# Two causal attentions of a decoder layer: scores by whole groups of four heads over eight accumulator banks, turns and contexts in a new order, turned copies handed out by a list

**Trace summary.** One profiled execution on the slowest core, in us unless ns is written; L12 is line 12 of the kernel. 1 busy time (PEld: TensorE's weight loads), 2 busy tenths in 40 slices (PEclk: granted clock), 3 DMA queues, 4 the chain that ended last, 5 costly groups with the idle time before them and its releaser, 6 DMA issues. The chain is left out here.

```text
span 787.2 us, 16514 instructions; the slowest of 8 cores (777.2 to 787.2 us)
## 1 busy us (share of the span) xinstructions
PE 691.0 (88%) x6804; PEld 520.3 (66%) x6804; DVE 444.2 (56%) x947; ACT 323.3 (41%) x719; POOL 186.2 (24%) x189
## 2 busy tenths in 40 slices
PE   3868988888898888899995889999999988788998
PEld 2648777676876677688784456556556974545765
DVE  0759775986859678653554666666563243222111
ACT  2743552235433453222321666665664223432221
POOL 1013004510343004522241133333331012121211
PEclk9979999999999999987998899999999995858999
DMA  6060020202011020716102900000000692000800
GB/s 208 7 211 2 2 109 1 109 3 97 13 42 69 3 83 25 227 38 175 57 1 84 279 0 2 1 2 1 1 2 1 209 339 118 1 0 9 289 3 7
DMA packets 11162, 55.71 MB, mean 71 GB/s; under 512 B 2576, under 2 KB 4240, under 8 KB 6864
## 3 DMA queue, kind: packets, MB, share of 16 engines
q1 hardware_dynamic: 10944, 54.39, 20.9%
q10 hardware_dynamic: 144, 0.26, 0.2%
HBM read 54.46 MB, written 0.13 MB: 69 GB/s over the span
## 5 line engine op out<-in xcount | busy, mean ns | idle before, releaser
L1159 DVE SCALAR_TENSOR_TENSOR dn_ct<-dn_raw,dn_cw,dn_ct 128x256 f32<-128x256 f32 x192 | 88.5, 529 | 1.9 <-ACT dn_ct L988 1.7
L1645 POOL TENSOR_SCALAR mla_prob<-mla_prob,mla_rec 128x1601 f32<-128x1601 f32 x32 | 51.4, 1605 | 120.4 <-DVE mla_rec L1717 120.4
L709 PE MATMUL bank<-xnT,dn_w 128*128 128x256 f32 x256 | 68.6, 423 | 5.8 <-DMA dn_w<-in_dn_w 3.3
L1693 DVE TENSOR_REDUCE mla_nh<-bank 128x1 f32<-128x800 f32 x64 | 60.6, 987 | 11.4 <-PE bank L1575 11.2
L709 PEld LDWEIGHTS bank<-xnT,dn_w 128*128 128x128 f32 x256 | 52.6, 213 | 16.0 <-DMA dn_w<-in_dn_w 3.5
L1575 PE MATMUL bank<-mla_rot,mla_q 64*128 64x400 f32 (+1 forms) x256 | 56.4, 548 | 2.2 <-DVE mla_q L1563 1.6
L977 ACT ACTIVATE dn_raw<-bank 128x512 f32<-128x512 f32 x32 | 18.8, 595 | 90.2 <-PE bank L709 77.4
L1669 ACT ACTIVATE mla_prob<-bank,mla_nm 128x800 f32<-128x800 f32 x32 | 29.7, 929 | 56.8 <-DVE mla_nm L1696 56.8
L1609 PE MATMUL bank<-mla_PT,mla_kv 128*64 128x256 f32 (+1 forms) x416 | 51.1, 386 | 2.0 <-ACT mla_cT L1657 2.0
L1591 PE MATMUL bank<-ident,mla_prob 128*128 128x128 f32 x384 | 48.0, 273 | 2.2 <-DVE mla_PT L1706 2.2
L1591 PEld LDWEIGHTS bank<-ident,mla_prob 128*128 128x128 f32 x384 | 44.3, 144 | 3.5 <-DVE mla_PT L1706 3.2
(11 more groups left out here) (278 smaller groups left out, 1408.9 us busy)
## 6 DMA issues: line engine op xcount, KB each, us to landing
moe_ring<-in_m_w SPq DMA_DIRECT2D x16, 1152.0 KB, 16.3
dn_w<-in_dn_w SPq DMA_DIRECT2D x4, 2048.0 KB, 9.5
dn_wz<-in_dn_wz SPq DMA_DIRECT2D x4, 1024.0 KB, 7.4
dn_wo<-in_dn_wo SPq DMA_DIRECT2D x4, 1024.0 KB, 6.2
fold_square<-in_mla_square SPq DMA_DIRECT2D x4, 768.0 KB, 5.6
fold_wide<-in_mla_wide SPq DMA_DIRECT2D x4, 640.0 KB, 4.1
fold_low<-in_mla_low SPq DMA_DIRECT2D x1, 1536.0 KB, 6.6
ffn_gate<-in_f_gate SPq DMA_DIRECT2D x1, 1024.0 KB, 6.6
```

Source lines behind the costliest of these rows:

```text
L709: last = nc.tensor.matmul(m.bank[:, bank, SEQ * a:SEQ * a + SEQ], w[:, k, 2 * hf + a, HW * ch:HW * ch + HW], m.xnT[:, k, :], start=(k == 0 ...
L1159: t.scalar_tensor_tensor(out=ct[s][:, ch, j], in0=raw[:, ch, j, i:i + SEQ], scalar=cw[s][:, j, ch, i:i + 1], in1=ct[s][:, ch, j], op0=ALU. ...
L1645: self.nc.gpsimd.tensor_scalar(self.prob[:, u % 2, :], self.prob[:, u % 2, :], self.rec[:, u % 2:u % 2 + 1], 1.0, ALU.mult, ALU.mult).then ...
L1693: nc.vector.tensor_reduce(self.nh[:, u % 2, half:half + 1], m.bank[:, 2 * half:2 * half + 2, 0:width], mybir.AxisListType.XY, ALU.max, neg ...
```

**Starting point.**

- median of 3 runs: 790.54 us (789.94 to 808.54)
- execution that the profile shows, span of its slowest core (core 3): 787.2 us
- spans of the eight cores: 777.2 to 787.2 us
- granted TensorE clock, mean of each core: 0.924 to 0.936
- first attention, from the first score to the last output product: 644.29 to 674.2 us
- second attention, the same: 680.56 to 710.02 us
- experts and end: 710.1 to 787.2 us

**Reference program.**

```python
x = x + _L1_attn_ref(_layernorm(x), Wq, Wk, Wv, Wp)        # 16 heads of 16, 4 key heads, T = 256
x = x + _L1_xattn_ref(_layernorm(x), ctx_512, Wq, Wkv_expand, Wout)   # 16 heads of 16, keys from the context
x = x + _L1_ffn_ref(_layernorm(x), ...)                    # 64 experts, top 8

# _L1_attn_ref, after Q, K, V and the rotary positions
scores = jnp.einsum('bkgtd,bksd->bkgts', Qg, K) * scale
causal = jnp.tril(jnp.ones((T, T), dtype=bool))
scores = jnp.where(causal, scores, jnp.finfo(scores.dtype).min)
attn = jax.nn.softmax(scores, axis=-1)
out = jnp.einsum('bkgts,bksd->bkgtd', attn, V)
out = out.reshape(B, N_Q_HEAD, T, HEAD_SIZE).transpose(0, 2, 1, 3).reshape(B, T, N_Q_HEAD * HEAD_SIZE)
return out @ Wp.T

# _L1_xattn_ref, after qh, kh and vh
scores = jnp.einsum('bhqd,bhkd->bhqk', qh, kh) * inv_sqrt_d
scores = jnp.where(causal, scores, jnp.finfo(scores.dtype).min)
attn = jax.nn.softmax(scores, axis=-1)
out = jnp.einsum('bhqk,bhkd->bhqd', attn, vh)
out = out.transpose(0, 2, 1, 3).reshape(b, sq, H)
return out @ Wout.T
```

**Patch.** Scores are issued by whole groups of four heads. Group 1 writes banks 4 to 7 and the other groups banks 0 to 3, so that groups 0 and 1 are issued without a wait between them (`a = 0` waits for the second half of the rotated keys before group 1), group 2 waits for the masks of group 0 and group 3 for those of group 2. TensorE then issues turns 0 and 1, the scores of group 3, and from there turn, contexts, turn, outputs, with no scores between them. ScalarE copies turned units 2 and 4 and VectorE the other six, where each had four. ScalarE does the exponentials of units 0 to 4 first, then the copies between those of the rest. VectorE masks six heads before its first reciprocal, and takes the second half of the rotated keys after the first four masks instead of before them.

```diff
--- before.py
+++ after.py
@@ -1886,18 +1886,23 @@
                                          start=True, stop=True)
         last.then_inc(self.s_ck, 1)
 
-    def score(self, pe, a, h):
-        g, r = h // GH, h % GH
-        if h >= 4:
-            pe.wait_ge(self.s_nm, G * GH * a + h - 3)
-        part = slice(32 * r, 32 * r + 32)
-        self.nc.tensor.matmul(self.m.bank[:, r, 0:SEQ], self.qT[part, g, :], self.kT(a)[part, g, :],
-                              start=True, stop=True).then_inc(self.s_sc, 1)
+    def score_columns(self, h):
+        return self.m.bank[:, h % GH + (GH if h // GH == 1 else 0), 0:SEQ]
+
+    def scores(self, pe, a, g):
+        if g == 1 and not a:
+            pe.wait_ge(self.s_kk, 3)
+        if g >= 2:
+            pe.wait_ge(self.s_nm, G * GH * a + GH * (1, 3)[g - 2])
+        for r in range(GH):
+            part = slice(32 * r, 32 * r + 32)
+            self.nc.tensor.matmul(self.score_columns(GH * g + r), self.qT[part, g, :], self.kT(a)[part, g, :],
+                                  start=True, stop=True).then_inc(self.s_sc, 1)
 
     def turn(self, pe, a, j):
         pe.wait_ge(self.s_pn, UNITS_A * a + j + 1)
         if j >= 2:
-            pe.wait_ge((self.s_pa, self.s_pd)[j % 2], G * a + j // 2)
+            self.wait_turned(pe, a, j - 2)
         for c in range(C):
             for i in range(2):
                 last = self.nc.tensor.transpose(self.m.bank[:, 4 + j % 2, P * (2 * c + i):P * (2 * c + i) + P],
@@ -1906,8 +1911,8 @@
 
     def contexts(self, pe, a, g):
         n = G * a + g
-        pe.wait_ge(self.s_pa, n + 1)
-        pe.wait_ge(self.s_pd, n + 1)
+        self.wait_turned(pe, a, 2 * g)
+        self.wait_turned(pe, a, 2 * g + 1)
         if g:
             pe.wait_ge(self.s_ot, n)
         for c in range(C):
@@ -1931,19 +1936,17 @@
         else:
             pe.wait_ge(self.s_kk, 2)
             pe.wait_ge(self.s_vc, 1)
-        for h in range(4):
-            self.score(pe, a, h)
-        for j in range(UNITS_A):
-            if j == 2 and not a:
-                pe.wait_ge(self.s_kk, 3)
-            if j < UNITS_A - 2:
-                self.score(pe, a, 4 + 2 * j)
-                self.score(pe, a, 5 + 2 * j)
-            self.turn(pe, a, j)
-            if j >= 2 and j % 2 == 0:
-                self.contexts(pe, a, j // 2 - 1)
-            if j >= 3 and j % 2:
-                self.outputs(pe, a, (j - 3) // 2)
+        self.scores(pe, a, 0)
+        self.scores(pe, a, 1)
+        self.scores(pe, a, 2)
+        self.turn(pe, a, 0)
+        self.turn(pe, a, 1)
+        self.scores(pe, a, 3)
+        for g in range(1, G):
+            self.turn(pe, a, 2 * g)
+            self.contexts(pe, a, g - 1)
+            self.turn(pe, a, 2 * g + 1)
+            self.outputs(pe, a, g - 1)
         self.contexts(pe, a, G - 1)
         self.outputs(pe, a, G - 1)
 
@@ -1977,6 +1980,15 @@
             last = self.nc.scalar.activation(self.S[:, h, :], self.S[:, h, :], ACT.Exp, bias=self.nm[:, h:h + 1], scale=-1.0,
                                              accum_out=self.tot[:, h:h + 1])
         last.then_inc(self.s_ex, 1)
+
+    SCALAR_TURNS = [2, 4]
+    VECTOR_TURNS = [0, 1, 3, 5, 6, 7]
+
+    def wait_turned(self, eng, a, j):
+        if j in self.SCALAR_TURNS:
+            eng.wait_ge(self.s_pa, len(self.SCALAR_TURNS) * a + self.SCALAR_TURNS.index(j) + 1)
+        else:
+            eng.wait_ge(self.s_pd, len(self.VECTOR_TURNS) * a + self.VECTOR_TURNS.index(j) + 1)
 
     def turned(self, a, j):
 
@@ -1996,13 +2008,15 @@
         self.nc.scalar.activation(self.OT[:, g, :], self.m.bank[:, 6, 0:P], ACT.Copy).then_inc(self.s_ot, 1)
 
     def scalar_softmax(self, act, a):
-        for j in range(UNITS_A):
+        for j in range(5):
             self.exponentials(act, a, j)
-            if j >= 2 and j % 2 == 0:
-                self.scalar_turned(act, a, j - 2)
-            if j >= 5 and j % 2:
-                self.scalar_contexts(act, a, (j - 5) // 2)
-        self.scalar_turned(act, a, UNITS_A - 2)
+        self.scalar_turned(act, a, 2)
+        self.scalar_contexts(act, a, 0)
+        self.exponentials(act, a, 5)
+        self.exponentials(act, a, 6)
+        self.scalar_turned(act, a, 4)
+        self.scalar_contexts(act, a, 1)
+        self.exponentials(act, a, 7)
         self.scalar_contexts(act, a, 2)
         self.scalar_contexts(act, a, 3)
 
@@ -2027,7 +2041,7 @@
     def masked(self, dve, a, h):
 
         dve.wait_ge(self.s_sc, G * GH * a + h + 1)
-        self.nc.vector.tensor_tensor_reduce(out=self.S[:, h, :], in0=self.m.bank[:, h % GH, 0:SEQ], in1=self.mask[:],
+        self.nc.vector.tensor_tensor_reduce(out=self.S[:, h, :], in0=self.score_columns(h), in1=self.mask[:],
                                             scale=-self.SCALE, scalar=3.0e38, op0=ALU.add, op1=ALU.min,
                                             accum_out=self.nm[:, h:h + 1]).then_inc(self.s_nm, 1)
 
@@ -2046,16 +2060,26 @@
     def vector_softmax(self, dve, a):
         if not a:
             dve.wait_ge(self.mask_loaded, 16)
-        for j in range(UNITS_A):
-            self.masked(dve, a, 2 * j)
-            self.masked(dve, a, 2 * j + 1)
-            if j >= 1:
-                self.reciprocals(dve, a, j - 1)
-            if j >= 4 and j % 2 == 0:
-                self.vector_turned(dve, a, j - 3)
-        self.reciprocals(dve, a, UNITS_A - 1)
-        self.vector_turned(dve, a, UNITS_A - 3)
-        self.vector_turned(dve, a, UNITS_A - 1)
+        for h in range(GH):
+            self.masked(dve, a, h)
+        if not a:
+            self.vector_keys(dve, 2)
+        for h in range(GH, GH + 2):
+            self.masked(dve, a, h)
+        for j in range(5):
+            self.reciprocals(dve, a, j)
+            self.masked(dve, a, GH + 2 + 2 * j)
+            self.masked(dve, a, GH + 3 + 2 * j)
+            if j == 2:
+                self.vector_turned(dve, a, 0)
+            if j >= 3:
+                self.vector_turned(dve, a, (1, 3)[j - 3])
+        self.reciprocals(dve, a, 5)
+        self.reciprocals(dve, a, 6)
+        self.vector_turned(dve, a, 5)
+        self.reciprocals(dve, a, 7)
+        self.vector_turned(dve, a, 6)
+        self.vector_turned(dve, a, 7)
 
     def add(self, dve, a):
         dve.wait_ge(self.s_y, a + 1)
@@ -2377,7 +2401,6 @@
             atts.vector_keys(dve, 0)
             atts.vector_queries(dve)
             atts.vector_keys(dve, 1)
-            atts.vector_keys(dve, 2)
             for a, use in ((0, OWN5), (1, OWN6)):
                 atts.vector_softmax(dve, a)
                 atts.add(dve, a)
```

**Forecast.** TensorE's order at half clock was taken to set the two attentions' length. Savings of 9 us (clock low) or 17 (clock back) gave a middle of 14.5, hence 776 us, between 768 and 784.

**Outcome.** Change in run time: -2.7%.

The changed kernel takes 768.32 us (765.28 to 769.25) against 790.24 us, a ratio of 0.9726 with an interval of 0.9694 to 0.9757: 21.9 us less.

The account below looks back on a forecast made before the run.

Parts of the forecast that it names:

- the order at 9 us: Both attentions with the clock low: 5 us saved in the second (to 24.5 us) and 4 in the first, none hidden.
- a return of the clock from the middle on: Attentions: the clock rises mid-attention, each ends near 20 us and the sum saved is 17; held a little likelier than not.
- a run of turns and contexts without scores: TensorE's order from the middle of an attention on; before, the clock rose only behind such a run, ending the second attention.
- TensorE's work: One attention at half clock: 1.4 and 2.8 for scores, 8 turns and 4 contexts of 1.1, outputs 4 to 5; about 22 us.
- 2.5 us of waits and tail: Second attention: waiting for first probabilities and the tail, put at 2 us, with the attention walked out at 24.5 us.
- a middle between two sums: Saving taken as 14.5 us, between 9 with the clock low and 17 if the clock rises; it gives 776 us.
- The saving of 4: First attention: 4 us less, as masks 4 and 5, first reciprocal and first turn now stand behind the late keys.
- the sum of 17: Both attentions: 17 us saved in all if the clock rises from the middle on and an attention ends near 20.
- The experts: The experts' stretch: they keep their work; no saving was forecast there.
- The way to the other side: Attentions: later first turn and VectorE copies leave TensorE waiting, each as long or 2 us longer, 794 us; slower had 0.02.

**Why the prediction was right in its direction and range, and short by 7.7 us.**

**The main cause.** TensorE's order gave most of the gain. With the scores of four heads issued together, over the same four banks and with every other engine's stream untouched, the kernel took 775.8 us, 14.8 us less than the 790.6 measured beside it (11 to 23 by the interval), out of 21.9 us for the whole change. On a core with nearly the same mean granted clock (0.62 against 0.59; low for 17.1 of 22.6 us against 23.9 of 29.0) the second attention then took 22.6 us instead of 29.0. Two things are in that: four heads take 1.24 us at half clock where two took 1.22, so that all score steps of the attention together take 4.4 us in place of 7.9 (lengths of their rows in the trace, added up); and TensorE no longer waits at the output product (2.6 us in an attention, 0.4 after) for a ScalarE copy that stood behind exponentials of scores that TensorE itself had issued late. The Trainium skill, page "TensorE: Matmul & The Clock Gate", section "Part 3: Packing small matmuls — row/col tiling", states that products on different row groups of the array run at the same time. The trace agrees: the four heads of a group stand on different rows, and four at half clock cost what two do.

**The clock** gave less than the order. The prediction had put the order at 9 us (24.5 us for the second attention and a saving of 4 in the first, all at half clock) and a return of the clock from the middle on at 8 more (20 us for the second attention). The return came: in the second attention of the slowest core the clock was back 8.4 us in, where the kernel before had it low for 24 us, and the mean rose from 0.59 to 0.90. The reason that was forecast for it, a run of turns and contexts without scores, is not shown: in that attention the clock rose 1.1 us after the last scores had ended, with one turn between, and in the first attention of the same core 6.6 us after them. So the forecast of the return was right in part by luck. What the clock is worth is read from cores that run the same program with the fall at different moments, all second attentions of the changed order (in the rows: the stretch, its length, the busy time of TensorE, its weight loads, VectorE, ScalarE and GpSimd, the granted clock, and two of DMA):

```profile
666.26:682.90 16.64, 11.50 (x136) 7.52 (x136) 10.51 (x46) 10.04 (x38) 7.43 (x16) 1.00 0.00 1
```

```profile
656.30:674.60 18.30, 13.97 (x135) 9.13 (x136) 10.46 (x46) 10.22 (x38) 7.40 (x16) 0.81 0.00 1
```

```profile
663.70:682.90 19.20, 15.22 (x136) 10.18 (x136) 10.46 (x46) 10.26 (x38) 7.43 (x16) 0.73 0.00 0
```

These three read 16.6 us at a clock of 1.00, 18.3 at 0.81 and 19.2 at 0.73 (the third is of a run whose edit lies in the first attention only). That is about 1 us for each tenth of the clock. Carried on to 0.59 it gives an estimate of 20.5 us for the new order at the old clock. So of the 11.5 us that the second attention lost, some 8.5 are the order and 3 the clock. For the first, with 21.8 us at 0.69 and 18.7 at 1.00, the same step gives about 22.8 at the old clock, so 6.6 us of 7.6 are the order. Both are estimates by a straight line.

They price the clock in the new order. In the old order it is dearer, as two second attentions of one run show, in which the kernel before had five products of no use ahead of its first turn:

```profile
673.10:700.30 27.20, 22.80 (x146) 13.89 (x146) 9.43 (x44) 11.58 (x40) 7.45 (x16) 0.69 0.00 1
678.80:704.10 25.30, 20.23 (x146) 12.71 (x146) 9.43 (x44) 11.59 (x40) 7.45 (x16) 0.80 0.00 1
```

That is 1.7 us for each tenth. At that price the rise from 0.59 to 0.90 is worth an estimate of 5 us, and the order has the other 6 of the 11.5. So the shares depend on which of the two is counted first: 6 to 8.5 us for the order and 3 to 5 for the clock in the second attention, and in both attentions together 12 to 15 for the order, where 9 were forecast, and 4 to 7 for the clock, where 8 were forecast.

**The step that missed** is TensorE's work. The prediction added it up to 22 us from single rows, for an attention wholly at half clock, and put 2.5 us of waits and tail on top. With the groups alone, at a mean clock of 0.62, TensorE was busy for 18.4 us and the attention took 22.6. Three things are in the difference of the work: a group of four was taken at 1.4 us and measured 1.24; the last six steps ran almost wholly at full clock and took 4.2 us, where 1.1 each give 6.6; and the steps overlap, so that their lengths from first to last add up to 19.9 us, about 1 us more than TensorE was busy. The waits missed the other way: 4.2 us there and 4.65 in the changed kernel, and not 2.5.

**The number** 776 was a middle between two sums, 9 us with the clock low and 17 with the clock back. The clock came back, and the attentions gave 19.1 us. So of the 7.7 us some 2.5 come from the middle (14.5 in place of 17), 2.1 from the attentions and 1.5 from the experts; of the rest 0.3 is that the kernel before measured 790.2 in place of 790.5, and what is left lies outside these stretches, where no run here places it.

**The first attention** was forecast to gain less than the second, because the late half of the keys now stands behind four masks. It gained 7.6 us against 11.5, so the order of the two was right. The saving of 4 was for half clock throughout; the estimate above gives the order 6 to 6.6 us there, and the sum of 17 left 7.5 for this attention with the clock back. The late keys make a hole of 2.8 us between the first two groups of scores, in which the clock falls. That hole is the cause of the fall: with six products of no use in that hole the clock held at 1.00 and the first attention took 18.7 us instead of 21.8, but the kernel's time stayed at 768.1 us against 768.3.

**The rest of the change.** Eight banks, the first two groups whole and the new streams of VectorE and ScalarE, but the scores of groups 2 and 3 in pairs, took 783.4 us, about 5 us less than the 788.5 measured beside it. On top of the groups, the banks and the streams took the second attention from 20.8 to 17.6 us and left the first at 21.8. At nearly the same clock they are worth 2.4 us in the second: with the groups alone a core at 0.84 took 20.7 us,

```profile
666.60:687.30 20.70, 14.73 (x135) 8.90 (x136) 9.19 (x44) 11.17 (x40) 7.45 (x16) 0.84 0.00 1
```

and the changed kernel took 18.3 at 0.81 (above). Banks and streams are not taken apart. The shares of the turned copies did nothing that shows: 768.4 us with the old ones.

**The experts** were to stay as they were. They and the end took 77.5 us before and 76.0 after (medians of the cores), with their work unchanged. The difference goes with the clock: it falls once more near their start, for 6.8 us on six cores of the kernel before (77.5 us there), and on the changed one for 6.8 us on two cores, 3.4 on four (76.0 us) and not at all on two. The slowest core is one of these two, and they took 74.4 us on it:

```profile
689.10:763.50 74.40, 69.01 (x280) 47.55 (x278) 12.87 (x32) 17.39 (x35) 13.80 (x17) 1.00 0.23 82
```

**The way to the other side**, copies on VectorE that leave TensorE waiting in each step (794 us), did not come. In the second attention of its slowest core TensorE waits 1.0 us for these copies in the changed kernel.

**The clock as a theory of its own** was tested on the old order. With 12 or 13 products of no use in each attention the clock was 1.00 throughout, and the attentions took 24.3 and 23.8 us against 29.4 and 29.1; the kernel took 779.8 us, 8.8 less. So the old order did pay for its clock, at least 5 us in an attention, but at full clock it still took up to 7.2 us more than the new one (16.6), a bound that includes the added products. The straight line through the two rows with five such products, carried on to 1.00, gives an estimate of 22 us for the old order and those five, 5 more than the new one.

**What to carry to other kernels.**

Issue whole groups that fill all row groups of TensorE, and look at what stands in the other engines' in-order streams behind each small step: a wait at one product can be a wait for scores that TensorE issued late itself. When the granted clock of a stretch changes along with its order, compare cores of one run that have different clocks; they give the price of the clock without another kernel. The price holds for that order alone: a tenth of the clock was worth 1 us in the new order and 1.7 in the old one. A stretch at half clock need not owe most of its length to the clock.

**What the runs showed of the hardware.**

- Work of no use paid: twelve 128x256 products in an attention made it 5 us shorter, since the clock stayed at 1.00 instead of 0.59. At full clock four in a row took 1.99 us and six 2.86, so that the twelve are an estimated 5 us of added TensorE work.
- The same program has second attentions of 16.6 to 18.4 us on the eight cores of one execution, by when the clock falls and rises. The Trainium skill, page "TensorE: Matmul & The Clock Gate", section "What's actually happening", says that the same kernel shows different numbers of slow products from run to run; the trace agrees in kind, with the difference from core to core of one execution.
- In the second attention of the kernel before (core 3) the clock stayed at 0.50 for 23.9 us, with TensorE busy for 20.56 of them, full stretches of 1.5 us among them:

```profile
685.00:708.90 23.90, 20.56 (x120) 11.79 (x118) 6.91 (x30) 8.40 (x29) 5.99 (x13) 0.50 0.00 0
```

In the changed kernel (core 0) it came back after 3.4 us, with TensorE busy for 3.3. What in the order of the products decides this, no run here isolates.
